# Three re-orderings in an eight-stage layer chain: when a second band, a second batch's split and a routed gate take their turn

### What is the reference?

```python
def _L2_attn_ref(x, Wq, bq, Wk, bk, Wv, bv, Wo, bo):      # B, S, D, H = 2, 256, 128, 16
    q, k, v = ((x @ W + b).reshape(Bb, Ss, H, HD) for W, b in ((Wq, bq), (Wk, bk), (Wv, bv)))
    scores = jnp.einsum('bthd,bshd->bhts', q, k) / jnp.sqrt(HD) + alibi[None]
    attn = jax.nn.softmax(jnp.where(causal, -jnp.inf, scores), axis=-1)
    return jnp.einsum('bhts,bshd->bthd', attn, v).reshape(Bb, Ss, Dd) @ Wo + bo

def _L3_attn_ref(x, Wq, Wk, Wv, Wo, bo, rel_k_table, rel_v_table):
    sim = jnp.einsum('bid,bjd->bij', q, k) * scale
    idx = jnp.clip(r[None, :] - r[:, None], -16, 16) + 16
    sim = sim + jnp.einsum('btd,tsd->bts', q, rel_k_table[idx]) * scale
    attn = jax.nn.softmax(sim, axis=-1)
    out = jnp.einsum('bij,bjd->bid', attn, v) + jnp.einsum('bts,tsd->btd', attn, rel_v_table[idx])

def _L3_ffn_ref(hidden_states, w_gate, w1_e, w3_e, w2_e, w1_s, w3_s, w2_s):
    scores = jax.nn.sigmoid(x @ w_gate.T)                  # the gate: grouped top-k of 16 experts
    g, u = jax.nn.silu(jnp.einsum('th,efh->tef', x, w1_e)), jnp.einsum('th,efh->tef', x, w3_e)
    routed = jnp.einsum('tef,ehf,te->th', g * u, w2_e, combine)
```

### What was edited?

Three parts. In `Clipped.order` the preparation, store and skewed load of band 1 are placed among and behind the value steps of batch 0, in the stage's head, instead of in the first two steps of the main loop. In `Paired.order`, kind 2 only, both splits of batch 1 and fetch 4 are placed ahead of the first scores, instead of at t = 8 and 12; the two waits that protect the shared PSUM bank name the later step. In `Clipped.__init__` the tail begins after `av` 119 instead of after `exp` 127, so that `av` 118 and 119 are done ahead of Routed's gate instead of behind it.

```diff
--- before.py
+++ after.py
@@ -508,7 +508,7 @@
         S["y_out"] = C.flag("y_out", [(k,) for k in range(16)], 16)
         S["y_ar"] = C.flag("y_ar", [()] if kind == 2 else [], 16 * 10)
         if kind == 2:
-            C.lent[2].append((S["v_lin"], 0, 0))
+            C.lent[2].append((S["v_lin"], 1, 0))
             C.lent[3].append((S["v_scores"], 9))
         splits = [s for s in self.plan if s[0] in ("sa", "sb")]
         stored = lambda b, x: (S["y_store", x], b)
@@ -532,6 +532,8 @@
         if self.kind:
             first = [(s, 0, x) for x in (1, 0) for s in ("lin", "sa", "first")]
         plan += first + [("fetch", k) for k in range(4)]
+        if self.kind:
+            plan += split(1, 1) + split(1, 0) + [("fetch", 4)]
         ahead = [("scores", t) for t in range(5)] + [("rows", 0)] + [("scores", t) for t in range(5, 12)] if self.kind else []
         plan += ahead
         for t in range(N + D + 3):
@@ -558,7 +560,7 @@
                 plan.append(("group", k, 0))
             if 5 < t < N + 5 and t % 5 == 2 and ("rows", t // 5 - 1) not in ahead:
                 plan.append(("rows", t // 5 - 1))
-            if at in ((3, 8) if b else (8, 12)) and b + 1 < NB:
+            if at in ((3, 8) if b else () if self.kind else (8, 12)) and b + 1 < NB:
                 plan += split(b + 1, 1 if at == (3 if b else 8) else 0)
                 if t == 12:
                     plan.append(("fetch", 4))
@@ -604,7 +606,7 @@
             if self.kind == 2 and key[0] == 0:
                 for x in self.sixth:
                     w.wait_ge(*x)
-                w.wait_ge(S["v_lin"], 0, 0)
+                w.wait_ge(S["v_lin"], 1, 0)
             if self.kind == 2 and key[0] == 5:
                 w.wait_ge(S["s_rows"], 0)
             w.wait_ge(S["y_fetch", k % 5], k)
@@ -2324,7 +2326,7 @@
             S["y_gather", r] = C.flag(f"y_fetch{r}", [(p,) for p in range(r, 32, 2)], 16)
         for r in range(5):
             S["y_band", r] = C.flag(f"y_store{r}", [(n,) for n in range(r, 128, 5)], 16)
-        late = self.plan.index(("exp", 127)) + 1
+        late = self.plan.index(("av", 119)) + 1
         self.tail = len(self.plan) - late
         few = set(self.plan[late:])
         self.ring = Turns(self.plan, 3, {"backv": S["v_backv"], "backs": S["s_backs"], "q": S["s_q"], "k": S["s_k"], "rel": S["s_rel"],
@@ -2334,19 +2336,23 @@
 
     def order(self):
         plan, N = [("init",), ("turn",), ("q", 0), ("k", 0), ("table",), ("rel", 0), ("qr", 0), ("lay", 0), ("skew", 0)], 128
-        plan.extend(("vals", 0, k, hf) for k in range(NT) for hf in range(2))
+        for k in range(NT):
+            plan.extend([("vals", 0, k, 0), ("vals", 0, k, 1)])
+            if k == 1:
+                plan.extend([("qr", 1), ("lay", 1)])
+        plan.append(("skew", 1))
         for n in range(0, N + 14, 2):
             p, first = n // 4, n % 4 == 0
             ahead = n < N and p + 1 < 32
             if first:
-                if ahead:
+                if ahead and p > 0:
                     plan.extend([("qr", p + 1), ("lay", p + 1)])
                 if 0 <= p - 1 < 32:
                     plan.append(("gather", p - 1))
             else:
                 if 0 <= p - 2 < 32:
                     plan.append(("rep", p - 2))
-                if ahead:
+                if ahead and p > 0:
                     plan.append(("skew", p + 1))
             for m in (n, n + 1):
                 if 0 <= m - 4 < N:
```

### What did one profiled run look like?

The page is one execution under the profiler, slowest core; times in us unless marked ns, Lnnn a source line. Parts: engine busy times, 40 slices in busy tenths (PEclk is TensorE's granted clock), DMA queues, the critical chain, the costliest instruction groups (busy, mean ns, idle before and its releaser), DMA issues. The chain is left out here.

```text
span 2202.9 us, 44920 instructions
## 1 busy us (share of the span) xinstructions
PE 1993.3 (90%) x17737; PEld 1180.2 (54%) x17737; DVE 1458.2 (66%) x2871; ACT 1106.3 (50%) x1932; POOL 821.0 (37%) x1161
## 2 busy tenths in 40 slices
PE   7888889999978999998999899999799999999889
PEld 3343556666644454554665444445465666666546
DVE  6775688888678777773566685121677677767474
ACT  2565455555513444555322566322576675757433
POOL 4554443333127748442010421000535345453033
PEclk8999999999999999999999899999999999999999
DMA  3430111111224434210201320000565664656152
GB/s 123 142 117 2 30 31 31 34 26 31 84 87 131 133 94 142 77 34 15 93 12 54 100 80 11 33 0 1 175 202 174 187 208 142 201 176 180 46 116 59
DMA packets 184424, 199.14 MB, mean 90 GB/s; under 512 B 55970, under 2 KB 153046, under 8 KB 179734
## 3 DMA queue, kind: packets, MB, share of 16 engines
q1 hardware_dynamic: 184214, 196.27, 30.4%
HBM read 93.53 MB, written 92.08 MB: 84 GB/s over the span
## 5 line engine op out<-in xcount | busy, mean ns | idle before, releaser
L1346 ACT ACTIVATE AR<-PS 128x1024 f32<-128x1024 f32 x160 | 162.5, 1024 | 124.1 <-PE PS L1097 123.2
L782 ACT ACTIVATE AR<-PS 128x1024 f32<-128x1024 f32 x160 | 162.6, 1023 | 89.9 <-PE PS L639 44.8
L1201 DVE TENSOR_REDUCE AR<-PS 128x2 f32<-128x768 f32 (+1 forms) x192 | 160.0, 864 | 48.4 <-PE PS L1078 24.4
L2676 POOL TENSOR_TENSOR RA<-AR,RA 128x288 f32<-128x288 f32 x128 | 88.0, 697 | 268.4 <-DVE RA L2549 137.4
L2620 ACT ACTIVATE AR<-PS,AR 128x512 f32<-128x512 f32 x256 | 173.9, 686 | 27.7 <-DVE AR L2538 27.3
L2538 DVE TENSOR_REDUCE AR<-PS 128x2 f32<-128x1024 f32 x128 | 156.8, 1225 | 12.9
L2445 PE MATMUL PS<-AR 64*128 64x200 f32 (+2 forms) x1280 | 145.2, 351 | 2.3 <-ACT AR L2620 1.6
L1903 POOL TENSOR_TENSOR AR<-AR 128x1024 f32<-128x1024 f32 x32 | 75.5, 2358 | 173.6 <-DVE AR L1756 173.6
L2457 PEld LDWEIGHTS PS<-CC,AR 64*128 64x128 f32 x2048 | 77.7, 140 | 94.4 <-issue 75.9
L2457 PE MATMUL PS<-CC,AR 64*128 64x64 f32 x2048 | 92.1, 229 | 34.8 <-ACT AR L2604 13.2
L2445 PEld LDWEIGHTS PS<-AR 64*128 64x128 f32 x1280 | 110.0, 191 | 5.1 <-ACT AR L2620 2.2
(11 more groups left out here) (368 smaller groups left out, 5020.0 us busy)
## 6 DMA issues: line engine op xcount, KB each, us to landing
ZD<-RC SPq DMA_DIRECT2D x32, 1152.0 KB
AR<-ZD SPq DMA_DIRECT2D x32, 640.0 KB
ZP<-AR SPq DMA_DIRECT2D x128, 160.0 KB, 2.7
SP<-AR SPq DMA_DIRECT2D x40, 384.0 KB, 2.6
AR<-SP SPq DMA_DIRECT2D x128, 96.0 KB
RA<-SP SPq DMA_DIRECT2D x32, 384.0 KB
SP<-AR SPq DMA_DIRECT2D x40, 256.0 KB, 2.9
RC<-RC SPq DMA_DIRECT2D x64, 130.0 KB
```

The source lines that it names most:

```text
L782: e.activation(self.PT[m % 6], C.PS[:, 2 * s:2 * s + 2, :], ACT.Exp).then_inc(S["s_turned"].sem, 1)
L1201: i = e.tensor_reduce(nm[:, :, 4 * up + q:4 * up + q + 1], src[:, :, a:a + wd], AX, ALU.max, negate=True)
L1346: e.activation(self.PT[m % 6], C.PS[:, 2 * s:2 * s + 2, :], ACT.Exp).then_inc(S["s_turned"].sem, 1)
L2676: e.tensor_tensor(self.XM[:, 2 * q:2 * q + 2, :], self.PP[n % 5][:, :, 128 * q:128 * q + 144], W["edge"].unsqueeze(1).broadcast_to((128, 2 ...
```

### What were the times without the change?

| | value |
|---|---|
| median time, 3 runs | 2198.23 us |
| the profiled execution's time / its span | 2204.63 / 2202.9 us |
| TensorE (PE) busy | 1993.3 us, 90% of the span |
| VectorE / ScalarE / GpSimd busy | 66% / 50% / 37% |
| mean granted TensorE clock | 0.974 |
| granted clock, 1552 to 1567 us / 1574 to 1580 us (Clipped) | 1.00 / 0.54 |
| granted clock, 2030 to 2046 us / 2052 to 2067 us (entry of Routed) | 1.00 / 0.73 |

### What was predicted before the run?

TensorE was taken to bound the kernel, busy 90% of the span. Gains of 5.5 (Clipped), 3 (Paired) and 2.5 us (Routed) sum to 11; with 1 us for new collisions, forecast 2188 us, range 2180 to 2195.

### What happened to the run time?

Run time stayed within half a per cent, down by 0.43%.

The kernel after takes 2190.9 us (median of 8 runs, 2183.86 to 2195.73); the kernel before took 2201.3 us in the same comparison (8 runs, 2197.02 to 2205.6). The ratio is 0.9957, with a 95% interval of 0.9942 to 0.9971: 9.5 us less, between 6.4 and 12.8. The ratio is the estimate of the comparison and not the quotient of the two medians, which lie 10.4 us apart; wherever this text says how much less or more a kernel took, it is the ratio times the time before. The forecast was 2188 us, 10 us under the time known then.

A forecast was written before the change was run, and what follows sets the result against it.

The forecast's parts named there:

- 1 us for collisions: Whole kernel: 1 us allowed for new collisions, set against the 11 us sum of the three gains.
- The term for the third attention (Paired): Waits for fetch 4 (2.78 us) and the first fetch (1.51 us): first goes with its slow products, other shortens; net 3 us.
- TensorE's own work is only moved: In Paired: the change moves TensorE's work without reducing it; part of the net 3 us estimate.
- The term for the fourth attention (Clipped): Start of Clipped: band 1 ready earlier removes about 5 of 6.15 us idle and about 2 us slow clock; net 5.5 us.
- the 1 us of the forecast: Start of Clipped: TensorE's idle time left over once about 5 of its 6.15 us are removed.
- The feared delay of band 0 by the early store: Start of Clipped: the early store shares DMA engines with band 0's load, which may put off scores 0 by 1 or 2 us.
- The term for the entry of the last block (Routed): Gate's 3.45 us wait for the last exponentials: products taking 1.95 us run inside it, instead of 3.68 behind; net 2.5 us.
- Part is given back to later waits: Entry of Routed: later waits in the mixed tail take back part of the saving; net 2.5 us remains.
- The other side that was named: GpSimd's extra splits delay Experts' third norm and scores 0, band 1's store delays band 0: 2202 us; slower by over 0.2%: 0.04.

### Why the prediction came out, and where it was wrong

The time came out 9.5 us lower (2201.3 to 2190.9 us, ratio 0.9957, 0.9942 to 0.9971), and the forecast was about 10 us less, from three terms that sum to 11 and 1 us for collisions. The total held by luck, because errors in the terms cancelled: in the traces the three measured 7.6, 3.8 and -2 us instead of 3, 5.5 and 2.5. Each is off, and one has the wrong sign.

**The main cause is the third attention's early split of batch 1.** With both splits and the fetch that reads them moved ahead of the first scores, and nothing else changed, the kernel took 9.0 us less (ratio 0.9959, 0.9942 to 0.9975). The band of the fourth attention prepared early gave, alone, 2.9 us less, and the shorter tail ahead of the last block's gate, alone, 4.6 us more.

**The term for the third attention (Paired) was 3 us and measured 9.0 by time, 7.6 by the traces.** The step that failed is the reading of TensorE's own rows: the forecast counted TensorE's wait of 2.78 us for the fifth fetch (fetch 4), with the slow products behind it, and that of 1.51 us for the first fetch, took "TensorE's own work is only moved", and so took the rest of the stretch as TensorE's. It was the chain behind the waits that set the pace. In an execution of the old order at full clock (the run with only the shorter tail of the third part, Routed's), TensorE was not on the chain of waits from 1221 to 1244 us: split product, two splits on GpSimd, a store of 4.23 us on which the sync queue stood, fetch 4 and the next fetch, and then the third transfer of the rows behind them. In that execution TensorE waited 1.34 and 2.45 us for the rows and 2.02 us for the fetch, and 3.6 us more went by at the two split products and their turns in the shared PSUM bank; the stretch from Experts' last transposes to the next split product took 28.4 us, and with the part in 20.1. The profiled execution of before has the same chain, with TensorE absent from it between 1222.5 and 1239.9 us, but TensorE's rows there hide it: its products ran at a granted clock of 0.64 and 0.50 from 1233 to 1242 us and so reached the rows only 0.73 us early. The slow products were not free: that execution took 31.0 us for the stretch, 2.6 more than the one at full clock. But without them the old order is still 8.3 us longer than the new: with 21 filler products placed in the waits the clock was 1.00 and the stretch took 28.9 us. How much of the 9.0 us is the clock's stays open, since only four executions of the old order were profiled. How the 8.3 us divide between the chain and the products' turns is read from one trace and was not tested. Of the splits and the early fetch it is the splits: with these early and fetch 4 left in its old place the kernel still took 7.7 us less (ratio 0.9953 to 0.9978).

The two split products now run among the last products of the feed-forward block ahead (Experts). They lengthened the stretch from its last gate product to its last output product by 0.6 us (75.4 to 76.0 on average), and not by their own 1.7 (0.86 each from start to start): TensorE's wait of 1.51 us for the first fetch went, as forecast, and 0.69 us of idle time, ended by ScalarE, is left in its place.

**The term for the fourth attention (Clipped), whose second band is now prepared, stored and loaded early, was 5.5 us and measured 3.8 us in the traces; by time it was 2.9 us, with an interval from 5.9 less to 0.4 more.** The mechanism was right: the band's wait of VectorE is gone, and TensorE's idle time fell to 2.21 us, in each of the three traces with the part. Two sizes were off. With the old order TensorE's idle time there was between 4.90 and 6.15 us, and the execution that the forecast had was the longest; and what remains is not the 1 us of the forecast, because ScalarE copies the next queries behind its exponentials. The feared delay of band 0 by the early store can be bounded only: the whole stretch is shorter by 3.8 us with it included.

**The term for the entry of the last block (Routed), whose gate now comes behind the value products of `av` 118 and 119, was 2.5 us and has the wrong sign.** What was forecast did happen: the value products ran inside the wait, in 1.94 us instead of 3.68, and the gate waited 1.58 instead of 3.45 us. But the shorter tail also shifted how the two stages' steps alternate. TensorE waits 3.82 us for a copy and 2.89 us for the reciprocal of the sums, both VectorE's, where it waited 0.83 and 1.39. The copy stands behind the gate's last maximum in both kernels, and begins 3.0 us after the copy that ScalarE makes at the same point, instead of 1.9; and two of Routed's products, 2.0 us, which TensorE ran in that time before, now come behind the wait. Between its last product and the reciprocal VectorE now has the gate's last steps, 1.5 us, which it had ahead of that product before. So the five waits of the stretch sum to 10.7 us instead of 8.1. Behind the longer ones its products ran at half clock (16 value products in 3.68 us instead of 1.95). With nothing else changed this part cost 4.6 us (0.06% to 0.36% of the time); in the traces, from the last scores to the end, about 2 us, a difference within their scatter. With the other two parts in and this one left out, the kernel took 11.0 us less than before instead of 9.5, a difference that the intervals don't resolve. "Part is given back to later waits" was in the forecast; it was all given back and more. The Trainium skill, page "TensorE: Matmul & The Clock Gate", section "Architectural detail", says that ScalarE's and VectorE's queues are strictly in order. The traces agree: the copy's input was ready at 2049.9 us in the kernel after, and the copy began at 2052.93, right behind the gate's last maximum. Timeline, VectorE:

```profile
2052.93 0.67 DVE L2550 COPY RA<-PS 128x512 f32<-128x512 f32 x1
```

The other side that was named, GpSimd's extra splits holding up Experts' third norm, did not come: GpSimd's part of the norm ran at 1164.83 us and the first split of batch 1 only at 1169.34.

### What carries over to other kernels?

When a bound engine waits for a transfer, follow the chain of waits back to the instruction that began it, through the queue that issued it: here waits of 2 to 3 us were the visible end of a chain that ran 17 to 23 us beside TensorE, and the whole chain could start about 50 us earlier. A slow clock on the bound engine can hide how far behind another chain is, so look at a second execution before pricing a wait. Moving the border between two interleaved stages re-deals the order on every engine: compare each engine's sequence, not only the steps that were meant to move, and count all waits of the mixed stretch.

### What did the runs show of the hardware?

The same code on the same inputs doesn't get the same clock. Of the executions with Paired's old order and no fillers, in the profiled one of before the granted clock was 0.64 and 0.50 in two stretches from 1233 to 1242 us, in the run with Clipped's part alone 0.73 in the corresponding six microseconds, and in the run with Routed's part alone 1.00, with idle times of 2.02 and 2.45 us in it. The stretch from Experts' last transposes to the next split product took 31.0, 28.5 and 28.4 us in them. Up to Experts' last gate product, where all eight kernels have the same code, the executions stand between 1127.1 and 1136.9 us, a scatter as large as the effect of the whole change. The Trainium skill, page "TensorE: Matmul & The Clock Gate", Part 1, says of a kernel's first products that the number of those at the lower clock varies from run to run; these traces show the like in the middle of a kernel. Idle time stood ahead of the low stretches shown here, but it need not bring one, as the run with Routed's part alone shows.
